# A graph network kernel: where its opening stores default columns, scatters factors and fetches edge fields

## The chip, the cores and the metric

The kernel runs on one core of a Trainium2 chip. The metric is the device time of one execution in microseconds, the median over several. The core has a matrix engine (TensorE, PE in the profile), a vector engine (VectorE, DVE), a scalar engine (ScalarE, ACT), a general engine (GpSimd, POOL) and a queue engine (SyncE, SP). All of them work from their own instruction queues and meet at semaphores; 16 DMA engines move data between HBM and the on-chip memory.

## The reference

There are 50,000 nodes with 256 features and 25,000 edges (`src`, `dst`, a weight, 64 attributes). Four blocks follow each other, each with a residual and a layer norm:

```
x = layernorm(x + L0(x))   # GCN over src with weights, degrees by src, two dense layers
x = layernorm(x + L1(x))   # attention over dst, 8 heads, with edge attributes
x = layernorm(x + L2(x))   # two attention convolutions with self loops, 4 heads
x = layernorm(x + L3(x))   # two residual GCN blocks (degrees by dst), one dense layer
```

For L0 an edge counts by weight x factor(src) x factor(dst), where a factor is 1/sqrt(degree), with a degree of 1 + the sum of the weights. A node without edges has the factor 1.

## The kernel before

The edges are padded to 128 x 196 (EP = 25,088) and the nodes to 128 x 392 (NP = 50,176), so each of the 128 partitions holds 196 edges or 392 nodes. Nodes go through the dense stages in 98 groups of 4 tiles (128 rows each), edges in 49 groups of 4 or 28 of 7. The program is a row of phases (`phase(...)`); each holds one block, in which every engine has its own list of work, and ends when all engines are done; after it a short block clears the phase's semaphores.

The phases up to the first attention are these.

- `sort()` sorts edge numbers by `dst` and by `src` on DVE (a bitonic network, with TensorE turning the array over for the wide steps). SP loads the keys first; GpSimd makes a table of pairs (`dst`, weight) in edge order meanwhile.
- `marks()` makes for both orders the flags and indices: `edge_idx` (which edge stands at a sorted place), `scatter_idx` (the node, where a place is the last of its node, else far out of bounds), and so on. It also fills the node table `node_tab_d` with each node's own number.
- `opening()` is one block with six pieces of work. `weights` loads and combines the weight matrices. `edge_table` makes the edge fields in edge order (8 attention terms from the attributes by 14 steps of 7 matmuls, `src`, weight) and stores them as `edge_fields`, 64 bytes an edge. `projection` multiplies all nodes by one matrix and stores rows of 264 words in `xw`: 256 features, and 8 more columns, in which the first holds the default row number of a sum, the second the factor 1.0, the rest zero. `fetch_table` fetches, by 196 indirect DMAs of 128 rows each, the pairs in `src` order and then the fields in `dst` order. `degrees` sums weights over equal nodes for both orders, by scans on DVE with two turns of a few rows on TensorE (`Totals.tensor_turns`) and a root on ACT. `scatter_nodes` writes, by 196 indirect DMAs, row number and factor of each `src` node into the extra columns of `xw`.
- `sum_edges("sum0", ...)` gathers rows of `xw` by edge and sums them by `src` node.
- `first_pass()` takes all nodes through L0, the norms, and L1 and L2 as for nodes without edges. GpSimd gathers each node's sum row there (4 indirect DMAs a group) and adds a bias (`add_bias`), and between them runs `locate`: in the first 49 groups it scatters 4 times a group the edge slot of each target node into `node_tab_d`, and from then on it fetches for each edge, with 28 batches of 7 indirect DMAs, the slot of its source node (`loc`).
- `second_pass()` does L3 for all nodes as without edges. Then `project_edges`, `attention` and `sum_edges("sum1", ...)` do L1 for the edges, and `slot_pass("gat_in", ...)` norms and projects the 25,088 edge slots in 49 groups. On GpSimd gat_in has only `add_bias`, after TensorE has turned a group and before SP stores it. `loc` is first read by the phase after gat_in.

The order within an engine's list is the order in which it works. In `opening()` GpSimd does the pairs, waits for the stored fields table, fetches the fields, waits for the projection's stores (`p_stored`), and then scatters the factors. TensorE does the weight products, the 14 steps of the edge table, the projection, and then the turns of `degrees`. ACT does the loads for the edge table, the projection's copies, and then the two roots. DVE does the weights, the edge table, the `src` degrees, and the `dst` degrees.

Of the kernel before, what the change touches and what calls it, by code (L numbers as in the profile page):

```python
# [100 lines left out]
def build(nc, a, out):  # L101
    with ExitStack() as whole:
# [91 lines left out]
        def weights(ph, made, ps_ww, ps_r, ps_c):  # L194
# [19 lines left out]
            products = ph.sem("products")  # L214
# [58 lines left out]
            def dve_part(dve):  # L273
# [11 lines left out]


# [15 lines left out]
                dve.wait_ge(products, 1)  # L302
                st.then(nc.vector.tensor_copy(ww1[:, :, :], ps_ww[:, :, 0:D]))
                dve.wait_ge(products, 2)
                st.then(nc.vector.tensor_tensor(mlp_bias[:, :], ps_c[:, 0:2], b1_col[:, :], ALU.add))
                dve.wait_ge(products, 3)
                st.then(nc.vector.tensor_copy(c6_all[:, :], ps_r[:, 0, 0:D]))
                st.then(nc.vector.tensor_copy(c7_all[:, :], ps_r[:, 1, 0:D]))
# [21 lines left out]
            return sp_part, pe_part, dve_part  # L330


        def edge_table(ph, ps):
# [3 lines left out]
            at = ph.sb("at", [P, 2, GE, P])  # L337
            fields = ph.sb("fields", [P, ET, 16], I32)
            loaded, at_landed, at_used = ph.sem("loaded"), [ph.sem("at0"), ph.sem("at1")], ph.sem("at_used")
# [5 lines left out]
            def moves(sp):  # L345
                for dst, src in ((src_i, "src"), (ew, "edge_weight")):
                    sp.dma_start(dst[:, :], a[src].rearrange("(p t) -> p t", p=P)).then_inc(loaded, 16)
                with sp.Fori(0, groups // 2) as k:
                    for s in range(2):

                        sp.wait_ge(at_used, 2 * k + s + 1)
                        sp.dma_start(at[:, s, :, :], attr[:, bass.ds((2 * k + s) * GE, GE), :]).then_inc(at_landed[s], 16)
# [7 lines left out]
            def pe_part(pe):  # L360
                pe.sem_inc(at_used, 2)
                with pe.Fori(0, groups // 2) as k:
                    for s in range(2):
                        pe.wait_ge(at_landed[s], 16 * (k + 1))

                        pe.wait_ge(taken, 2 * k + s)
                        for j in range(GE):
                            last = nc.tensor.matmul(ps[:, s, j * 16:j * 16 + 16], at[:, s, j, :], v_e[:, :],
                                                    start=True, stop=True)
                            if j == GE - 1:  # L370
                                last.then_inc(terms, 1)
                        pe.wait_ge(terms, 2 * k + s + 1)
                        pe.sem_inc(at_used, 1)
                pe.wait_ge(taken, groups + 1)

            def dve_part(dve):
# [6 lines left out]
                with dve.Fori(0, groups // 2) as k:  # L383
                    for s in range(2):
                        dve.wait_ge(terms, 2 * k + s + 1)
                        nc.vector.tensor_copy(
                            fields[:, bass.ds((2 * k + s) * 2 * GE, 2 * GE), 0:AUX].bitcast(F32),
                            ps[:, s, 0:GE * 16].rearrange("p (t h) -> p t h", h=AUX)).then_inc(taken, 1)

            return moves, pe_part, dve_part, all_written  # L390


        def sort():
            with phase("sort") as ph:
# [6 lines left out]
                pair_loaded, paired, pair_stored = ph.sem("pair_loaded"), ph.sem("paired"), ph.sem("pair_stored")  # L401
                turned = ph.ps("turned", [P, 2 * SW])
# [38 lines left out]
                def _(sp):  # L441
# [24 lines left out]
                    sp.wait_ge(stored, 96)  # L466

# [151 lines left out]
        def locate(ph, t):  # L619

            row = ph.sb("slot_row", [P, ET, 2], I32)
            loc2 = ph.sb("loc2", [P, ET, 2], I32)
            numbered, moved = ph.sem("slot_numbered"), ph.sem("loc_moved")
# [3 lines left out]
            fetch_step, fetch_end = fetch_table(ph, "loc", node_tab_d[:, :], t["gather_idx"], loc2)  # L627
            rounds = 2 * half
# [14 lines left out]
            def step(pool, n):  # L643
                if n < half:
                    scatter(pool, n)
                elif (n - half) % 2 == 0 and (n - half) // 2 < ET // 7:
                    if n == half:
                        for b in range(7):
                            pool.wait_ge(written[b], 16 * ET // 7)
                    fetch_step(pool, (n - half) // 4, (n - half) // 2 % 2)  # L650

            def end(pool):
                for n in range((rounds - half + 1) // 2, ET // 7):
                    fetch_step(pool, n // 2, n % 2)
                fetch_end(pool)
                nc.gpsimd.tensor_copy(t["loc"][:, :], loc2[:, :, 0]).then_inc(moved, 1)
                pool.wait_ge(moved, 1)

            return begin, step, end, rounds

        def projection(ph, ps_t, ps_h, made):
# [4 lines left out]
            rows = ph.sb("rows", [P, 2, GN, RW])  # L666
            landed = [ph.sem(f"x_landed{b}") for b in range(4)]
            turned, flat, half_made, taken, preset = (ph.sem(n) for n in ("turned", "flat", "half_made", "taken", "preset"))
# [8 lines left out]
            def sp_part(sp):  # L677
# [15 lines left out]
            def pe_part(pe):  # L693
# [24 lines left out]
                in_slots(pe, NG, [(turn, 0), (product, 1)], 4)  # L718

            def act_part(act):  # L720
# [16 lines left out]
                act.wait_ge(preset, 3)  # L737
                in_slots(act, NG, [(flatten, 0), (take, 1)], 4)

            def pool_part(pool):  # L740
                nc.gpsimd.memset(rows[:, :, :, D].bitcast(I32), DEFAULT_ROW).then_inc(preset, 1)
                nc.gpsimd.memset(rows[:, :, :, D + 1], 1.0).then_inc(preset, 1)
                nc.gpsimd.memset(rows[:, :, :, D + 2:RW], 0.0).then_inc(preset, 1)

            def stored_all(eng):
                for b in range(2):
                    eng.wait_ge(stored[b], 16 * (NG // 2))

            return sp_part, pe_part, act_part, pool_part, stored_all


        def opening(pairs, fields):

            with phase("weights") as ph_w, phase("fields") as ph_e, phase("project") as ph_p, phase("degs") as ph_d:
# [3 lines left out]
                pairs_in, fields_in = ph_d.sem("pairs_in"), ph_d.sem("fields_in")  # L758
                pairs_step, pairs_end = fetch_table(ph_w, "pairs", edge_pair[:, :], order[SRC]["edge_idx"], pairs, pairs_in)
                w_sp, w_pe, w_dve = weights(ph_w, made, ps_t[0], ps_t[1], ps_h[:, 0, :])  # L760
                e_moves, e_pe, e_dve, e_written = edge_table(ph_e, ps_t[0])
                fields_step, fields_end = fetch_table(ph_e, "fields", edge_fields[:, :], order[DST]["edge_idx"], fields, fields_in)
                p_sp, p_pe, p_act, p_pool, p_stored = projection(ph_p, ps_t, ps_h, made)
                d_pe, d_act, d_dve = degrees(ph_d, (SRC, DST))
                s_dve, s_pool = scatter_nodes(ph_d)
                ph_w.clear_at_end()
                ph_e.clear_at_end()
                ph_p.clear_at_end()
                block = ph_d.block()
# [17 lines left out]
                @block.scalar  # L787
                def _(act):
                    e_moves(act)
                    p_act(act)  # L790
                    d_act(act, SRC)
                    d_act(act, DST)

                @block.tensor
                def _(pe):
                    w_pe(pe)
                    pe.wait_ge(made, 1)
                    e_pe(pe)
                    p_pe(pe)
                    d_pe(pe)  # L800

                @block.vector
                def _(dve):
# [5 lines left out]
                    dve.wait_ge(fields_in, 1)  # L809
# [3 lines left out]
        class Totals:  # L813
# [12 lines left out]
            def tensor_turns(self, pe, count, only_back=0):  # L826

                h = self.heads
                for n in range(0, 2 * count, 2):
# [56 lines left out]
        def degrees(ph, turns):  # L886
# [8 lines left out]
            def pe_part(pe):  # L895
                tot.tensor_turns(pe, 2 * len(turns))

# [26 lines left out]
            return pe_part, act_part, dve_part  # L924
# [480 lines left out]
        def first_pass():  # L1405

            U = 6
            with phase("first") as ph:
# [20 lines left out]
                loc_begin, loc_step, loc_end, loc_rounds = locate(ph, order[DST])  # L1429
# [46 lines left out]
                def _(pool):  # L1476
# [10 lines left out]
                    def find(k, u):  # L1487
                        loc_step(pool, group(k, u))
# [6 lines left out]
                    loc_begin(pool)  # L1495
                    straight(NG, [(gather, 0), (find, 0), (add_bias, 7)], U)
                    loc_end(pool)
# [786 lines left out]
```

## Time and profile before

| | us |
|---|---|
| median of 3 runs | 8622.51 (8582.19 to 8623.18) |
| profiled execution | 8590.78 |
| its span | 8589.0 |
| PE / DVE / ACT / POOL busy | 5250.4 / 4840.2 / 3705.6 / 4211.8 |
| mean granted TensorE clock | 0.814 of 2.4 GHz |

Busy times say little here, since the phases follow one another: each has its own engine or DMA that ends it. In the rows below, POOL's DMA_INDIRECT is the issue of one indirect DMA; x196 is one pass over all edges. What stands in brackets behind a row, or behind the bar of a grouped row, is idle time of the engine ahead of it and what ended that. A q behind an engine's name is its queue, which issues DMAs or waits.

### The profile page before, as it was taken

Reading aid. Unit: us, or ns where it says so; the run is one execution under the profiler, and the core shown is the slowest. Engines: PE = TensorE matmul, PEld = TensorE weight load, DVE = VectorE, ACT = ScalarE, POOL = GpSimd, SP = SyncE. Lnnn points to the kernel's source line nnn. Section 1 sums busy time; section 2 is a strip of 40 time slices with the busy share of each in tenths; the row PEclk is TensorE's granted clock in tenths of the full one; section 3 lists DMA queues with packets and bytes.
Section 4 is the critical chain, followed back from the end, with each engine's and each line's share of the span. In section 5 each row is a group of like instructions: output and inputs, shape, how many; then the busy total and the mean of one; then the engine's idle time right before and its main releaser. Section 6 shows DMA issues by size and latency. Waiting matters only on the chain. (4 is left out here: it accounts for less than half of the span.)

```text
span 8589.0 us, 105522 instructions
## 1 busy us (share of the span) xinstructions
PE 5250.4 (61%) x26204; PEld 4183.8 (49%) x26204; DVE 4840.2 (56%) x12539; ACT 3705.6 (43%) x7706; POOL 4211.8 (49%) x3512
## 2 busy tenths in 40 slices
PE   1893008999999899999889507300900284086077
PEld 0783006777777688888767406200800152054044
DVE  6100137877777677777711476227506794385388
ACT  0352026777888655555522106300600385264233
POOL 1775768666666355555477303540071124502677
PEclk9896559999999999999988659755955587597588
DMA  1572166666777455555455378747965785697586
GB/s 47 182 252 93 56 197 201 230 218 226 242 239 239 173 194 191 190 192 195 159 183 195 126 248 307 241 150 250 343 202 177 271 322 201 213 346 243 193 315 248
DMA packets 623021, 1823.89 MB, mean 212 GB/s; under 512 B 104876, under 2 KB 240306, under 8 KB 622606
## 3 DMA queue, kind: packets, MB, share of 16 engines
q1 hardware_dynamic: 494398, 1558.12, 51.4%
q0 software_dynamic: 126016, 255.86, 10.8%
q10 hardware_dynamic: 2448, 8.23, 0.3%
q8 instruction: 46, 0.75, 0.0%
q14 instruction: 113, 0.93, 0.0%
HBM read 945.66 MB, written 884.01 MB: 213 GB/s over the span
## 5 line engine op out<-in xcount | busy, mean ns | idle before, releaser
L1787 PE MATMUL second_ps_h<-w,second_t 128*128 128x256 f32 x3136 | 712.1, 380 | 14.3 <-ACT second_t L1849 6.7
L1787 PEld LDWEIGHTS second_ps_h<-w,second_t 128*128 128x128 f32 x3136 | 581.8, 190 | 89.1 <-issue 9.4
L1483 POOL DMA_INDIRECT first_got<-sums,first_xw_in x392 | 430.0, 1097 | 360.1 <-PE first_ps_t L1509 247.1
L1762 POOL TENSOR_TENSOR second_x<-second_h3a_out,b_all 128x1024 f32<-128x1024 f32 x98 | 232.3, 2370 | 654.2 <-DVE second_x L1898 609.3
L1071 DVE SCALAR_TENSOR_TENSOR sum_run<-sum_run,not_first_d,sum_rows 128x256 f32<-128x256 f32 x588 | 285.0, 485 | 355.7 <-ACT sum_rows L1032 283.7
L1085 PE MATMUL sum_carry<-sum_run,carry_mat_d 128*128 128x256 f32 x6 | 3.7, 715 | 745.6 <-DVEq L1074 745.6
L1544 PE MATMUL first_ps_h<-w,first_zt 128*128 128x256 f32 x1568 | 453.0, 412 | 0.0
L989 POOL DMA_INDIRECT sum_rows<-h3b,loc x196 | 189.0, 964 | 477.5 <-DVEq L1042 418.0
L1555 PE MATMUL first_ps_h<-wa,first_at 128*128 128x264 f32 x1568 | 374.9, 393 | 48.8 <-DVE first_x_in L1668 41.4
L1787 PE MATMUL second_ps_h<-wp,second_tp 128*128 128x256 f32 x1568 | 363.5, 385 | 43.2 <-DVE second_h3a_out L1876 37.6
L1567 PE MATMUL first_ps_h<-wb,first_bt 128*128 128x264 f32 x1568 | 365.5, 386 | 6.3 <-ACT first_h2a_out L1628 5.0
L1085 PEld LDWEIGHTS sum_carry<-sum_run,carry_mat_d 128*128 128x128 f32 x6 | 1.5, 313 | 746.5 <-DVEq L1074 746.5
L713 PE MATMUL project_ps_h<-ww,project_vt 128*128 128x256 f32 x1568 | 354.6, 379 | 0.7 <-ACT project_vt L726 0.7
L1555 PEld LDWEIGHTS first_ps_h<-wa,first_at 128*128 128x128 f32 x1568 | 294.7, 193 | 104.0 <-issue 37.3
L1787 PEld LDWEIGHTS second_ps_h<-wp,second_tp 128*128 128x128 f32 x1568 | 291.1, 190 | 98.8 <-issue 46.0
L1108 POOL DMA_INDIRECT gat_f_rows<-h2b,loc x196 | 185.8, 948 | 297.7 <-PEq L1091 238.2
L831 PE MATMUL gat_a_own_ends_turned<-ident,gat_a_own_ends 128*8 128x128 f32 x2 | 0.7, 374 | 535.7 <-DVEq L840 535.7
L1085 PE MATMUL sum_carry<-sum_run,carry_mat_s 128*128 128x256 f32 x2 | 1.2, 714 | 518.8 <-DVEq L1074 518.8
L1032 ACT ACTIVATE sum_rows<-sum_rows,weight_d 128x256 f32<-128x256 f32 x392 | 162.3, 494 | 356.8 <-DMA sum_rows<-h3a,loc 178.6
L1567 PEld LDWEIGHTS first_ps_h<-wb,first_bt 128*128 128x128 f32 x1568 | 290.3, 190 | 51.9 <-issue 7.3
L713 PEld LDWEIGHTS project_ps_h<-ww,project_vt 128*128 128x128 f32 x1568 | 290.4, 190 | 36.6 <-ACT project_vt L726 1.1
L1544 PEld LDWEIGHTS first_ps_h<-w,first_zt 128*128 128x128 f32 x1568 | 270.8, 192 | 69.8 <-issue 2.0
(428 smaller groups left out, 16827.7 us busy)
## 6 DMA issues: line engine op xcount, KB each, us to landing
sums<-sum_run SPq DMA_DIRECT2D x112, 896.0 KB, 4.0
x<-first_x_out SPq DMA_DIRECT2D x196, 512.0 KB, 6.8
xw<-project_rows SPq DMA_DIRECT2D x98, 528.0 KB, 3.0
first_xw_in<-xw SPq DMA_DIRECT2D x98, 528.0 KB, 4.8
h2a<-first_h2a_out SPq DMA_DIRECT2D x98, 528.0 KB, 7.9
h2b<-first_h2b_out SPq DMA_DIRECT2D x98, 528.0 KB, 6.2
project_x<-in_x SPq DMA_DIRECT2D x98, 512.0 KB
first_x_in<-in_x SPq DMA_DIRECT2D x98, 512.0 KB, 6.0
```

What stands on the lines that cost most here:

```text
L713: last = nc.tensor.matmul(ps_h[:, half, j * D:(j + 1) * D], vt[:, s, c, tile * P:(tile + 1) * P], ww1[:, c, :], start=c == 0, stop=c == 1)
L989: nc.gpsimd.indirect_dma_start(out=rows[:, u, j, :], out_offset=None, in_=source, in_offset=bass.IndirectOffsetOnAxis(ap=index[:, c:c + 1] ...
L1032: last = nc.scalar.activation(rows[:, u, j, 0:D], rows[:, u, j, 0:D], ACT.Copy, scale=(weights_of[:, bass.ds(g * GE + j, 1)] if factor_col ...
L1071: st.then(nc.vector.scalar_tensor_tensor(run[:, s, j, :], prev, t["not_first"][:, bass.ds(g * GE + j, 1)], rows[:, u, j, 0:D], ALU.mult, A ...
L1085: nc.tensor.matmul(carry[:, 0:D], t["carry_mat"][:, :], run[:, 1, GE - 1, :], start=True, stop=True).then_inc(carried, 1)
L1108: nc.gpsimd.indirect_dma_start(out=rows[:, u, j, :], out_offset=None, in_=table, in_offset=bass.IndirectOffsetOnAxis(ap=t["loc"][:, c:c + ...
L1483: nc.gpsimd.indirect_dma_start(out=got[:, b, j, :], out_offset=None, in_=sums[:, :], in_offset=bass.IndirectOffsetOnAxis(ap=xw_in[:, b, j, ...
L1544: last = nc.tensor.matmul(ps_h[:, j, 0:D], zt[:, s, c, j * P:(j + 1) * P], w2[:, c, :], start=False, stop=c == 1)
L1555: last = nc.tensor.matmul(ps_h[:, j, 0:RW], at[:, s, c, j * P:(j + 1) * P], wa[:, c, :], start=c == 0, stop=c == 1)
L1567: last = nc.tensor.matmul(ps_h[:, j, 0:RW], bt[:, s, c, j * P:(j + 1) * P], wb[:, c, :], start=c == 0, stop=c == 1)
L1762: nc.gpsimd.tensor_tensor(x4[:, u, :, :], h3a_out[:, u % 2, :, :], b6_all[:, None, :].broadcast_to([P, GN, D]), ALU.add).then_inc(u6_done, 1)
L1787: last = nc.tensor.matmul(buf[:, j // 2, (j % 2) * D:(j % 2 + 1) * D], v[:, c, j * P:(j + 1) * P], w[:, c, :], start=c == 0, stop=c == 1)
```

## The change

Five things are changed.

- The default columns of `xw` are no longer part of the projection's rows. During the sort GpSimd fills a table `aux` of 128 x 392 x 8 words, and ACT stores it into the 8 extra columns by one DMA (pieces of 32 bytes); the sort's block ends when it has landed. The projection stores only 256 words a row.
- In the opening GpSimd goes from the pairs straight to the factor scatter. It waits neither for the projection's stores nor for fields.
- TensorE starts the projection as soon as its matrix is made (DVE makes that one first), does the edge table's 14 steps between groups 4 and 17 of it, and the `src` degrees' turns after groups 50 and 51; ACT does the root after group 54. The edge attributes are loaded by one DMA of 6.4 MB.
- In the first pass the fields fetch by targets takes the place of the fetch of `loc`; a phase of its own after it, `edge_degrees`, does the `dst` degrees.
- `loc` is fetched in gat_in: GpSimd issues 4 indirect DMAs ahead of each of its 49 bias additions.

```diff
@@ weights @@
+                dve.wait_ge(products, 1)
+                st.then(nc.vector.tensor_copy(ww1[:, :, :], ps_ww[:, :, 0:D]))
...
+                dve.sem_inc(ww1_made, 1)
...
-                dve.wait_ge(products, 1)
-                st.then(nc.vector.tensor_copy(ww1[:, :, :], ps_ww[:, :, 0:D]))
@@ edge_table @@
+                sp.dma_start(at[:, :, :], attr[:, :, :]).then_inc(at_landed, 16)
...
+            def pe_step(pe, n):
+                pe.wait_ge(at_landed, 16)
+
+                pe.wait_ge(taken, n)
+                for j in range(GE):
+                    last = nc.tensor.matmul(ps[n % 2][:, j * 16:j * 16 + 16], at[:, n * GE + j, :], v_e[:, :], start=True, stop=True)
+                last.then_inc(terms, 1)
@@ sort @@
+                    nc.gpsimd.memset(aux[:, :, 0].bitcast(I32), DEFAULT_ROW).then_inc(aux_set, 1)
+                    nc.gpsimd.memset(aux[:, :, 1], 1.0).then_inc(aux_set, 1)
+                    nc.gpsimd.memset(aux[:, :, 2:AUX], 0.0).then_inc(aux_set, 1)
...
+                @block.scalar
+                def _(act):
+                    act.wait_ge(aux_set, 3)
+                    act.dma_start(xw.rearrange("(p t) c -> p t c", p=P)[:, :, D:RW], aux[:, :, :]).then_inc(aux_stored, 16)
+                    act.wait_ge(aux_stored, 16)
@@ locate -> place_slots, find_slots @@
-            fetch_step, fetch_end = fetch_table(ph, "loc", node_tab_d[:, :], t["gather_idx"], loc2)
+            fetch_step, fetch_end = fetch_table(ph, "fields", edge_fields[:, :], t["edge_idx"], fields)
...
-                    if n == half:
-                        for b in range(7):
-                            pool.wait_ge(written[b], 16 * ET // 7)
...
+        def find_slots(ph, t):
...
+            def step(pool, n):
+                if n >= 7:
+                    pool.wait_ge(landed[n % 7], 16 * batch * (n // 7))
+                for c in range(n * batch, (n + 1) * batch):
+                    nc.gpsimd.indirect_dma_start(
+                        out=loc2[:, c, :], out_offset=None, in_=node_tab_d[:, :],
+                        in_offset=bass.IndirectOffsetOnAxis(ap=t["gather_idx"][:, c:c + 1], axis=0)).then_inc(landed[n % 7], 16)
@@ projection @@
-                    sp.dma_start(spread_over(xw)[:, bass.ds(g * GN, GN), :], rows[:, u % 2, :, :]).then_inc(stored[u % 2], 16)
+                    sp.dma_start(spread_over(xw)[:, bass.ds(g * GN, GN), 0:D], rows[:, u % 2, :, :]).then_inc(stored[u % 2], 16)
...
-                in_slots(pe, NG, [(turn, 0), (product, 1)], 4)
+                straight(NG, [(turn, 0), (product, 1), (between, 1)], 4)
@@ opening @@
+                first_turn, root_at = 50, 54
                 @block.gpsimd
                 def _(pool):
-                    p_pool(pool)
                     straight(EG, [(lambda k, u: pairs_step(pool, k, u), 0)])
                     pairs_end(pool)
-                    e_written(pool)
-                    straight(EG, [(lambda k, u: fields_step(pool, k, u), 0)])
-                    fields_end(pool)
-                    p_stored(pool)
                     s_pool(pool)
...
+                        if g == 24:
+                            e_out(act)
+                        if g == root_at:
+                            d_act(act, SRC)
...
+                        if g == 4:
+                            pe.wait_ge(made, 1)
+                        if 4 <= g < 4 + e_steps:
+                            e_pe(pe, g - 4)
+                        if first_turn <= g < first_turn + 2:
+                            totals.tensor_turns(pe, 1, first=g - first_turn)
...
-                    dve.wait_ge(fields_in, 1)
+        def edge_degrees(fields):
...
+                    totals.tensor_turns(pe, 2)
...
+                    d_act(act, DST)
...
+                    d_dve(dve, DST, fields, 8, 9)
@@ first_pass @@
-                    straight(NG, [(gather, 0), (find, 0), (add_bias, 7)], U)
+                    straight(NG, [(gather, 0), (place, 0), (add_bias, 7)], U)
@@ slot_pass @@
-                        in_slots(pool, SG, [(add_bias, 0)], U)
+                        straight(SG, [(lambda k, u: find_step(pool, U * k + u), 0), (add_bias, 0)], U)
+                        find_end(pool)
@@ the order of phases @@
         sum_edges("sum0", SRC, xw[:, :], src["gather_idx"], src["weight"], 0, factor_col=D + 1)
         early.close()
-        first_pass()
+        with phase("fetched") as ph:
+            fields = ph.sb("fields", [P, ET, 16], I32)
+            first_pass(fields)
+            edge_degrees(fields)
         second_pass()
```

## Rows read from the trace of the kernel before

**Rows 1.** Windows by stage: us; busy us (x instructions) of each engine; granted clock; DMA share; GB/s
```profile
187.00:210.00 23.00, 0.00 (x0) 0.00 (x0) 0.00 (x0) 0.00 (x0) 16.95 (x21) 1.00 0.87 188
244.00:300.00 56.00, 45.29 (x202) 44.05 (x203) 7.03 (x17) 0.00 (x0) 42.28 (x46) 0.50 0.45 120
440.00:690.00 250.00, 250.00 (x1389) 223.33 (x1388) 0.22 (x2) 128.19 (x174) 184.51 (x196) 1.00 0.78 252
736.00:1001.00 265.00, 1.27 (x4) 0.52 (x4) 8.77 (x22) 0.37 (x1) 193.93 (x196) 0.50 0.02 1
5131.00:5475.00 344.00, 249.31 (x1176) 204.36 (x1176) 202.02 (x588) 219.47 (x491) 117.13 (x49) 0.92 0.82 301
```

**Rows 2.** Single source lines: duration ns min/median/max, then first and last start
```profile
L607 POOL DMA_INDIRECT fetched_pairs<-edge_pair,edge_idx_s x196: 943/947/1158, 188.1 to 433.4; - x196
L607 POOL DMA_INDIRECT fetched_fields<-edge_fields,edge_idx_d x196: 941/947/957, 439.2 to 683.0; - x196
L945 POOL DMA_INDIRECT xw<-degs_val,scatter_idx_s x196: 983/985/1554, 736.4 to 988.7; - x196
L989 POOL DMA_INDIRECT sum_rows<-xw,gather_idx_s x196: 942/949/1170, 1003.0 to 1248.9; - x196
```

**Rows 3.** Timeline of DVE around 730 us: start, duration, instruction, idle before it
```profile
726.18 0.06 DVE L845 MEMSET degs_rows<- 1x1 f32 x1 [285.93 <-PE degs_ends_turned L831]
...
735.15 0.27 DVE L935 COPY degs_val<-dis_s 128x196 f32<-128x196 f32 x1
735.33 0.33 DVE L906 COPY weight_d<-fetched_fields 128x196 f32<-128x196 f32 x1
...
747.30 0.36 DVE L919 TENSOR_TENSOR dis_d<-degs_root,degs_pos 128x196 f32<-128x196 f32 x1
```

**Rows 4.** Timeline of the sort and of the weight loads
```profile
1.22 0.74 POOL L434 MEMSET sort_pair<- 128x784 int32 x1
1.81 6.45 SPq L448 DMA_DIRECT2D sort_keys<-in_dst  x1
...
18.15 0.43 DVE L483 TENSOR_SCALAR sort_keys<-sort_keys 128x512 int32<-128x512 int32 x1 [16.74 <-issue]
...
154.05 0.32 SPq L459 DMA_DIRECT2D sorted_words<-sort_words  x1
...
196.50 2.27 SPq L247 DMA_DIRECT2D weights_b_col<-in_L_b  x2
```

**Rows 5.** PE and DVE in the opening: three timeline rows, one source line
```profile
215.71 1.03 PE L269 MATMUL project_ps_t<-weights_w7t,weights_ln_cols 128*128 128x256 f32 x4
225.90 0.69 DVE L303 COPY ww<-project_ps_t 128x512 f32<-128x512 f32 x1
247.29 3.17 PE L368 MATMUL project_ps_t<-v_e,fields_at 128*128 128x16 f32 x14 [30.56 <-DMA fields_at<-in_edge_attr_pairs]
L713 PE MATMUL project_ps_h<-ww,project_vt x1568: 379/379/483, 303.2 to 725.6; 128*128 128x256 f32 x196
```

**Rows 6.** Timeline where one phase follows another (attention, sum1)
```profile
4917.10 1.79 DVE L1200 TENSOR_TENSOR gat_w<-att_alpha,att_top 128x1568 f32<-128x1568 f32 x1
4920.28 2.50 SPq L1010 DMA_DIRECT2D sum_rows<-edge_rows  x4
```

**Rows 7.** The stage gat_in: its source line on POOL, and one of its waits
```profile
L1973 POOL TENSOR_TENSOR gat_in_out_x<-gat_in_out_x,gat_all x49: 2340/2354/3057, 5144.2 to 5461.6; 128x1024 f32<-128x1024 f32 x49
ACT gat_in_out_x L1395 <- DMA x_in<-gat_in_out_x: 88.9, 47, 4.4
```

**Rows 8.** Groups of instructions on POOL: busy us, mean ns, idle before
```profile
L607 POOL DMA_INDIRECT first_loc<-node_tab_d,gather_idx_d x196 | 211.3, 1078 | 59.6 <-issue 59.3 <-DMA first_loc<-node_tab_d,gather_idx_d 0.3
L607 POOL DMA_INDIRECT fetched_fields<-edge_fields,edge_idx_d x196 | 185.4, 946 | 64.2 <-issue 59.5 <-DMA fetched_pairs<-edge_pair,edge_idx_s 4.8
```

**Rows 9.** Timeline of POOL in gcn_out, one round and the start of the next
```profile
8308.72 2.34 POOL L1969 TENSOR_TENSOR gcn_out_in_agg<-gcn_out_in_agg,gcn_out_in_h 128x1024 f32<-128x1024 f32 x1 [1.59 <-DMA gcn_out_in_agg<-sums]
...
8316.10 2.38 POOL L1969 TENSOR_TENSOR gcn_out_in_agg<-gcn_out_in_agg,gcn_out_in_h 128x1024 f32<-128x1024 f32 x1
```

More of the change, by code:

```diff
@@ L347, in moves, with table_out @@
                     sp.dma_start(dst[:, :], a[src].rearrange("(p t) -> p t", p=P)).then_inc(loaded, 16)
[L348 to L352, printed above, removed]
+                sp.dma_start(at[:, :, :], attr[:, :, :]).then_inc(at_landed, 16)
+            def table_out(sp):
                 sp.wait_ge(filled, 2)
@@ L358, in all_written @@
                 eng.wait_ge(written, 16)
[L360 to L374, printed above, removed]
+            def pe_step(pe, n):
[4 more added lines that the diff above has]
+                last.then_inc(terms, 1)
             def dve_part(dve):
@@ L382, in dve_part @@
                 dve.sem_inc(taken, 1)
[L383 to L390, printed above, removed]
+                for n in range(groups):
+                    dve.wait_ge(terms, n + 1)
+                    nc.vector.tensor_copy(
+                        fields[:, n * 2 * GE:(n + 1) * 2 * GE, 0:AUX].bitcast(F32),
+                        ps[n % 2][:, 0:GE * 16].rearrange("p (t h) -> p t h", h=AUX)).then_inc(taken, 1)
+            return moves, table_out, pe_step, groups, dve_part, all_written
         def sort():
@@ L646, in step, with end @@
                 elif (n - half) % 2 == 0 and (n - half) // 2 < ET // 7:
[L647 to L649 removed]
                     fetch_step(pool, (n - half) // 4, (n - half) // 2 % 2)
             def end(pool):
[L653 removed]
+                for n in range((2 * half - half + 1) // 2, ET // 7):
                     fetch_step(pool, n // 2, n % 2)
                 fetch_end(pool)
+                for b in range(7):
+                    pool.wait_ge(written[b], 16 * ET // 7)
+            return begin, step, end
+        def find_slots(ph, t):
+            loc2 = ph.sb("loc2", [P, ET, 2], I32)
+            moved = ph.sem("loc_moved")
+            landed = [ph.gather_sem(f"loc_landed{b}") for b in range(7)]
+            batch = 4
+            def step(pool, n):
[5 more added lines that the diff above has]
+                        in_offset=bass.IndirectOffsetOnAxis(ap=t["gather_idx"][:, c:c + 1], axis=0)).then_inc(landed[n % 7], 16)
+            def end(pool):
+                for b in range(7):
+                    pool.wait_ge(landed[b], 16 * ET // 7)
                 nc.gpsimd.tensor_copy(t["loc"][:, :], loc2[:, :, 0]).then_inc(moved, 1)
                 pool.wait_ge(moved, 1)
[L659 removed]
+            return step, end
         def projection(ph, ps_t, ps_h, made):
@@ L735, in take, with opening @@
                                              ps_h[:, half, :].rearrange("p (j d) -> p j d", j=2), ACT.Copy).then_inc(taken, 1)
[L737 to L754, printed above, removed]
+                straight(NG, [(flatten, 0), (take, 1), (between, 1)], 4)
+            return sp_part, pe_part, act_part
+        def opening(pairs):
+            with phase("weights") as ph_w, phase("project") as ph_p, phase("degs") as ph_d, phase("fields") as ph_e:
                 ps_t = [ph_p.ps(f"ps_t{b}", [P, 2, GN * P]) for b in range(2)]
@@ L808, in _ @@
                     s_dve(dve)
-                    dve.wait_ge(fields_in, 1)
+        def edge_degrees(fields):
+            with phase("dst_degs") as ph:
+                totals, d_act, d_dve = degrees(ph, (DST,))
+                block = ph.block()
+                @block.tensor
+                def _(pe):
+                    totals.tensor_turns(pe, 2)
+                @block.scalar
+                def _(act):
+                    d_act(act, DST)
+                @block.vector
+                def _(dve):
                     d_dve(dve, DST, fields, 8, 9)
@@ L824, in __init__, with tensor_turns @@
                 self.n = 0
-            def tensor_turns(self, pe, count, only_back=0):
+            def tensor_turns(self, pe, count, only_back=0, first=0):
                 h = self.heads
-                for n in range(0, 2 * count, 2):
+                for n in range(2 * first, 2 * (first + count), 2):
                     pe.wait_ge(self.asked, n + 1)
@@ L2200, in build @@
         dst, src = order
-        with phase("fetched") as ph:
-            opening(ph.sb("pairs", [P, ET, 4], I32), ph.sb("fields", [P, ET, 16], I32))
+        with phase("pairs") as ph:
+            opening(ph.sb("pairs", [P, ET, 4], I32))
         sum_edges("sum0", SRC, xw[:, :], src["gather_idx"], src["weight"], 0, factor_col=D + 1)
         early.close()
-        first_pass()
+        with phase("fetched") as ph:
+            fields = ph.sb("fields", [P, ET, 16], I32)
+            first_pass(fields)
+            edge_degrees(fields)
         second_pass()
```

81 lines of the change are left out of this document (40 added, 41 removed).

## The prediction

> **What bounds the kernel now.** I read the windows by stage first, then the start and end of every GpSimd line, then the waits of the stages that the change touches. The program is a row of phases with a barrier between them, so a saving inside a phase counts only where that phase's last work ends sooner. In the opening TensorE is busy all the time while the projection runs (250 of 250 us), and then 265 us pass in which only GpSimd works, at a DMA share of 0.02 [rows 1]. The GpSimd lines say why: the phase is three passes of 196 indirect DMAs in a row, the pairs (188.1 to 434), the fields (439.2 to 684) and the factor scatter (736.4 to 990), and the sum that follows starts at 1003.0 [rows 2]. The scatter is late twice over: DVE had asked for its first turn at 440 (726.18 less 285.93 idle) and got it when TensorE had finished the projection [rows 3], and the fields stand ahead of it in GpSimd's queue. So the chain of the opening is GpSimd's queue, and one pass of it (196 x 1.25 = 245 us) and a 46 us hole can go.
>
> **The sort (default columns).** Added: three memsets, by the one memset row near them (784 elements, 0.74 us) some 3 us for 3,136, so the store goes out at about 4.5 us; 50,176 pieces of 32 bytes, 1.6 MB, on ACT's DMA queue. The sort's compare chain, 18.15 to 154.05, covers it [rows 4]. Both ends for the store: the scatter moved 25,088 pieces of 8 bytes into the same columns at share 0.02 of 265 us, 5.3 us of all engines [rows 1], so 50,176 would take 11 us and their bytes 6 us at 252 GB/s: 17 us. Two loads of 128 pieces of 8 bytes held SP for 2.27 us [rows 4], 8.9 ns a piece: 445 us. I take the scatter's end, because it writes the same columns, while those loads were queued behind eighteen others at share 0.87 [rows 1]: hidden. Not hidden is what it does to the key loads that the sort waits for at its start; SP already stood 6.45 us at one of them [rows 4]. I take 5 us, ends 0 (they pass by) and the store's own 17 us.
>
> The Trainium skill (DMA: Bandwidth & Descriptors, Specifications) says that pieces under 512 bytes fall short of line rate, since the engine then reads, modifies and writes. The scatter's share shows no such price at 8 bytes; by the rule the store lies nearer its dear end, which is the slow rival below.
>
> **The opening.** Removed from GpSimd's queue ahead of the scatter: 196 fetches (245 us with their wait) and the wait for the projection's stores. The scatter now waits for DVE alone, and DVE for two turns on TensorE after groups 50 and 51 and a root on ACT after group 54. When is that?
> - TensorE's weight products end at 216.7 and DVE's four copies, the first of which takes 0.69 [rows 5], now come at once: 219. But the edge attributes are now one 6.4 MB load beside the weight loads, which already hold the DMAs at 0.87 [rows 1]; between 0 and 25 us (6.4 MB at 252 GB/s) I take 12: 231.
> - At group 4 TensorE waits for the rest of the weights, ready at 244 before, now 12 later and some 5 later again, because DVE waits for TensorE's products first: 261, a stall of a few us.
> - 98 groups took 422.4 us, 4.31 each [rows 5]. The 46 groups up to the first turn take 198 us, and the 14 edge steps laid between them 14 matmul instructions each: 3.17 us at granted clock 0.50 [rows 1, 5], at full clock between 1.6 and 3.17; I take 2.2, 31 us. The first turn stands at 490.
> - From there to the scatter's values 9.0 us passed before [rows 3]; now four groups (17 us) lie in it, partly beside it. I take 25 (ends 13 and 26): 515.
> - 196 scatters at 1.294 us [rows 2] end at 769, and the 13.3 us from there to the sum's first gather [rows 2] stay: 782 instead of 1003, **-220 us**.
>
> Everything fast (start 219, steps 1.6, no stall) gives 487 and -249; everything slow (start 244, a stall of 8, steps 3.17, and every scatter stretched by the 0.13 us that fetches cost more in the first pass [rows 8]) gives 546 and about -165. The projection itself ends near 690, covered by the scatter; 80 us of slack, 0.8 us a group, would have to go before it ended the phase. Its stores go out in 512 pieces of 1 KB instead of 128 of 4 KB: free at share 0.78 beside a saturated TensorE [rows 1]. What is late next is the turn after group 50, for GpSimd has the pairs at 440.
>
> **First pass.** 196 fetches of 64 bytes take the place of 196 of 8 bytes in the same slots. Per fetch the larger rows cost 946 ns in the opening, the smaller 1,078 here [rows 8], so size isn't what costs: 0, ends -2 and +10.
>
> **New phase for the target degrees.** The DVE chain ran from 735.33 to 747.66 at the end of the opening, under the scatter [rows 3]; now nothing covers it. 12.3 us, and a phase change, 1.4 us from the last DVE work to the first DMA of the next phase [rows 6]: 13.7; with a slower TensorE in it I take **+15**, ends 13 and 24.
>
> **gat_in (slots found).** Before, the 49 bias additions start 6.61 us apart (5144.2 to 5461.6, 48 steps), and ACT waits 47 times for the store of what they made (88.9 us) [rows 7]: GpSimd lies on that stage's loop. Four fetches now stand ahead of every addition. In gcn_out GpSimd does four scatters and one addition a round without a gap in 7.38 us [rows 9]; four fetches at 1.25 and 2.39 give 7.4. I take 7.5: 48 x 0.89 = **+42 us**. Ends: 7.38 with a shorter tail, +30; fetches stretched as in the first pass (0.13 each) and by the DMA share of 0.82 here [rows 1], 8.2 a round, +76.
>
> A GpSimd fetch took 946 ns beside an idle DVE and 1,078 beside the first pass's DVE work [rows 8]. The Trainium skill (SBUF — State Buffer, Who interferes with whom) explains such a gap by a port pair that DVE and GpSimd hold in turn and whole; the trace agrees where both work. By the undisturbed row the round is 7.4, by the disturbed one 7.9, 24 us more over the stage.
>
> **Sum.** +5 - 220 + 0 + 15 + 42 = -158. The profiled execution took 8590.8 us (span 8589.0): 8433. The median of the three runs is 31.7 us above it and they spread over 41 us, so on their level the sum is 8464. I name 8450, between the two.
>
> **The rivals.**
> - *The store comes out of the sort's cover in part.* For: its pieces are shorter than those of any other direct store here, and it starts just when the keys are being loaded. Against: the scatter's 0.02. At 4 ns a piece it ends at 205, 50 us after the compare chain; keys held for the whole of a 60 us store cost about the same. 8450 + 50 = 8500.
> - *The scatter starts late or runs slow beside the projection, or gat_in's rounds are stretched.* For: TensorE has no idle time into which the edge steps fit, GpSimd's issues were stretched in the first pass. Against: fetches beside the same projection kept 946 ns. The slow ends: 8450 + 55 = 8505, with gat_in at its dear end 8540.
> - *Slower: the store sets the end of the sort.* The sort's phase waits for it. At 8.9 ns a piece it ends at 450 instead of 158: +292, so 8740. It decides from 6.2 ns a piece on (a store of 312 us), where it eats the whole 158. For: the only row of short direct transfers. Against: that row is mostly queueing.
> - *The change doesn't do what it says:* the opening still ends with the projection's stores. That takes 80 us of extra projection; the gain then falls under 60 us net. Against: TensorE's pace was 4.31 throughout.
>
> **How the numbers follow.** Forecast 0.66 (its own range 8405 to 8490), store partly out of cover 0.13, late scatter or stretched gat_in 0.12, slow store 0.05, no gain or little 0.04. 0.5% is 43 us, about what runs of this kernel can tell from no change. The first three cases are faster by more than that nearly throughout, so faster 0.89, same 0.05, slower 0.06. The range runs from 8400 (the fast end of the opening with gat_in at its cheap end, 8382 to 8414 on the two levels) to 8540.
>
> **What would show it.** Sort: the last compare step within 10 us of 154 and the next phase's first DMA within 15 us of 160. Opening: scatter starting between 490 and 545 at 1.29 to 1.37 us each, the sum's first gather near 782, projection over before the scatter. A new DVE-only stretch of some 15 us after the first pass, whose length stays within 10 us. In gat_in, additions 7.4 to 8.0 us apart and no GpSimd wait for TensorE worth naming. The prediction is wrong if the sort's phase ends after 200, if the scatter starts after 560, or if gat_in grows by more than 80 us.

## The result, and where the time went

The changed kernel takes 8541.5 us (median of 4 runs, 8540.6 to 8549.8) against 8622.9 before (8582.2 to 8625.6): a ratio of 0.9917, 95 % interval 0.9891 to 0.9943. It is faster, but by much less than forecast: 81 us between the medians and 50 us between the two profiled executions (8590.78 and 8540.62), where the sum gave 158. The forecast was 8450 with a range of 8400 to 8540; the measured time lies above it.

The table is read from the start and end of each stage in the two traces, and compared with the terms of the sum.

| part | read from | before, us | after, us | change | forecast |
|---|---|---|---|---|---|
| sort | first POOL work of `marks` | 160.4 | 161.4 | +1 | +5 |
| opening, without that | sum0's first gather | 1003.0 | 785.3 | -219 | -220 |
| first pass | ACT's first to last instruction | 1612.9 | 1691.9 | +79 | 0 (-2 to +10) |
| target degrees | ACT's last there to PE's first in the second pass | 14.5 | 27.8 | +13 | +15 |
| gat_in | its first addition to the next stage's first fetch | 334.5 | 408.4 | +74 | +42 (30 to 76) |

The five make -52; the profiled executions differ by 50. Two terms are off by 30 us and more: the first pass, which lies far outside its ends, and gat_in, which lies at the dear end of its own.

Windows by stage of the changed kernel (columns as in [rows 1]): the opening ahead of the scatter, the scatter, the first pass, the target degrees, gat_in. The last line is the first pass of the kernel before.

```profile
440.00:516.00 76.00, 74.66 (x415) 66.09 (x414) 4.74 (x15) 38.08 (x52) 0.00 (x0) 1.00 0.70 235
520.00:772.00 252.00, 179.66 (x991) 160.05 (x989) 0.00 (x0) 91.79 (x125) 192.43 (x196) 0.87 0.54 172
1079.00:2771.00 1692.00, 1509.51 (x7440) 1169.94 (x7440) 1241.01 (x3914) 1259.56 (x2842) 1074.01 (x874) 0.96 0.65 215
2782.00:2798.00 16.00, 1.27 (x4) 0.51 (x4) 8.86 (x23) 0.37 (x1) 0.00 (x0) 0.50 0.13 40
5004.00:5425.00 421.00, 277.94 (x1176) 223.13 (x1176) 221.78 (x588) 217.58 (x491) 342.29 (x246) 0.85 0.70 247
```
```profile
1297.00:2910.00 1613.00, 1487.66 (x7441) 1154.71 (x7440) 1245.05 (x3914) 1258.50 (x2842) 1073.49 (x875) 0.99 0.69 225
```

What was a stretch in which only GpSimd worked [rows 1, fourth line] is now one in which TensorE works 180 of 252 us beside the scatter: the overlap that the change was forecast to make is there. In the first pass ACT, DVE and GpSimd do the same work in the same busy time as before, and yet the stage is 79 us longer: something waits.

Source lines of POOL in the changed kernel, answering to [rows 2, 7] (duration ns min/median/max, first and last start), and DVE's first turn, answering to [rows 3]:

```profile
L610 POOL DMA_INDIRECT pairs_pairs<-edge_pair,edge_idx_s x196: 940/944/1161, 189.5 to 434.2; - x196
L979 POOL DMA_INDIRECT xw<-degs_val,scatter_idx_s x196: 982/982/1022, 520.2 to 771.2; - x196
L1023 POOL DMA_INDIRECT sum_rows<-xw,gather_idx_s x196: 942/946/1199, 785.3 to 1031.2; - x196
L2009 POOL TENSOR_TENSOR gat_in_out_x<-gat_in_out_x,gat_all x49: 2347/2360/3019, 5016.7 to 5404.9; 128x1024 f32<-128x1024 f32 x49
```
```profile
494.93 0.06 DVE L882 MEMSET degs_rows<- 1x1 f32 x1 [54.94 <-PE degs_ends_turned L868]
```

The opening came out as worked out: pairs, no fields pass, the first turn at 494.9 (490 forecast), the scatter from 520.2 (515), the gather at 785.3 (782).

Where the first pass lost its time is seen in the timeline of ACT and DVE at a loop-back of the changed kernel (start, duration, instruction, idle before it):

```profile
2003.30 0.39 ACT L1671 ACTIVATE first_h2b_out<-first_ps_h 128x264 f32<-128x264 f32 x1 [0.50 <-PE first_ps_h L1601]
2008.68 0.67 ACT L1415 ACTIVATE first_ln_sd<-first_ln_mv,eps 128x4 f32<-128x4 f32 x3 [4.99 <-issue]
...
2009.01 0.18 DVE L1421 RECIPROCAL first_ln_rs<-first_ln_sd 128x4 f32<-128x4 f32 x1 [7.23 <-ACT first_ln_sd L1415]
```

In its waits over the stage (us in total, times, longest us):

```profile
ACT first_ln_sd L1415 <- issue: 59.0, 12, 5.4
```

And in what one of the two queues that load instructions moved during the stage (packets, MB, share), in the changed kernel and then in the kernel before (the other queue moved 13 and 12 packets):

```profile
q14 instruction: 88, 0.72, 0.2%
```
```profile
q14 instruction: 30, 0.25, 0.1%
```

ACT's list there is a loop of six groups a turn, of which 13 turns are made. At each of the 12 loop-backs (the jumps from the loop's end to its start) ACT stands for about 5 us, and "issue" says that it waits for no other engine and no data. In the kernel before there is no such wait. The trace has the jump itself: here ACT issues it at 2003.4, and its next instruction of any kind follows at 2008.6. The changed kernel loads 58 more instruction packets of 8 KB in this stage, about five a turn, four of them here between 2001 and 2014 us. DVE then waits 7.2 us for ACT's root, and TensorE for DVE. Windows ahead of that loop-back, in it, behind it and later:

```profile
1990.00:2003.00 13.00, 13.00 (x70) 10.67 (x70) 10.64 (x32) 10.73 (x23) 6.30 (x6) 1.00 0.71 225
2003.00:2009.00 6.00, 5.52 (x25) 3.47 (x24) 0.00 (x0) 0.71 (x3) 4.47 (x6) 1.00 0.99 390
2009.00:2022.00 13.00, 6.22 (x27) 5.00 (x25) 11.99 (x32) 9.26 (x20) 9.83 (x7) 0.74 0.23 70
2022.00:2040.00 18.00, 17.52 (x93) 14.02 (x92) 13.15 (x43) 13.94 (x32) 4.07 (x4) 1.00 0.59 195
```

TensorE runs on for some microseconds, is then busy 6.2 of 13 us, and its granted clock is 0.74 in that window, between its levels of 2.4 and 1.2 GHz. So 59 us of stalls became 79 us of stage: the same 7,440 matmuls cost 1509.5 busy us instead of 1487.7 at a mean clock of 0.96 instead of 0.99.

Why should ACT load its loop again? The change took ACT's projection out of a loop and wrote it out group by group (`straight` in place of `in_slots`). ACT's instructions ahead of the first pass's loop grew from 531 to 946, counted in the built programs without their plain jumps. The loop itself is the same 278 instructions. Theory A: it now lies in another place in the code, where a turn does not stay loaded. Theory B: the 64-byte rows, or the wait that was moved behind them, cost the time.

### The profile page after: what moved, and what is told of

Its sections match the earlier page's. It is cut to its first block and busy times, and to the rows that moved or that the text cites. A ratio compares the mean times of both kernels' runs of the same rounds, so it can differ in the third digit from the quotient of the medians.

```text
span 8538.8 us, 104857 instructions
## 1 busy us (share of the span) xinstructions
PE 5299.2 (62%) x26204; PEld 4211.2 (49%) x26204; DVE 4858.6 (57%) x12539; ACT 3703.5 (43%) x7706; POOL 4251.9 (50%) x3512
## 5 line engine op out<-in xcount | busy, mean ns | idle before, releaser
L1589 PE MATMUL first_ps_h<-wa,first_at 128*128 128x264 f32 x1568 | 396.2, 409 | 103.7 <-DVE first_x_in L1702 96.5
L2084 PE MATMUL gat_in_ps_h<-wa,gat_in_vt 128*128 128x264 f32 x784 | 232.7, 461 | 124.0 <-ACT gat_in_out_h_out L2134 123.7
```

The lines of the kernel that those rows point to most:

```text
L1589: last = nc.tensor.matmul(ps_h[:, j, 0:RW], at[:, s, c, j * P:(j + 1) * P], wa[:, c, :], start=c == 0, stop=c == 1)
L2084: last = nc.tensor.matmul(ps_h[:, j, 0:width], vt[:, s, c, j * P:(j + 1) * P], weight[:, c, 0:width], start=bias is None and c == 0, stop= ...
```

## The experiments

Each ratio is to runs of the kernel before that were made beside the experiment (medians 8610.7 to 8615.9 us). It is estimated from all these runs, so it is not exactly the quotient of two medians.

**ACT's code moved, nothing else.** Waits that are already met are added to ACT's idle time in the sort.

```diff
 act.dma_start(xw..., aux[:, :, :]).then_inc(aux_stored, 16)
+for _ in range(64):
+    act.wait_ge(aux_set, 3)
 act.wait_ge(aux_stored, 16)
```

> The changed kernel, with 64 waits that are already met added to ACT's list during the sort (they become 32 instructions), so that all later code of ACT lies 32 instructions further on; nothing else. Theory A (code): the first pass grew because ACT's loop body there, 278 instructions, now lies so that it is fetched anew at each loop-back (12 stalls of about 5 us on ACT, each with four 8,192-byte instruction packets). Moved, the stalls are gone, the first pass falls from 1707 us to 1600-1630, the time from 8541 to 8435-8460. Theory B (the fetch): the 64-byte rows, or the wait that was moved behind the fetch, cost the time: the stalls may go, the time stays within 10 us of 8541.

Measured: 8461.8 us, ratio 0.9836 (0.9809 to 0.9863). The 12 stalls are gone (the next instruction follows the jump after 0.2 to 0.3 us), the first pass takes 1615.4 us, 2.5 more than before the change. The window of its first pass, and the instruction queue in it:

```profile
1077.00:2692.00 1615.00, 1485.93 (x7440) 1154.93 (x7440) 1250.83 (x3914) 1256.12 (x2842) 1078.95 (x873) 0.99 0.69 225
```
```profile
q14 instruction: 29, 0.24, 0.0%
```

Extra instructions made the kernel 80 us faster. Theory B falls: with the same 64-byte fetches the stage is as long as with the 8-byte ones.

**The same cause in the kernel before.**

```diff
+@block.scalar
+def _(act):
+    for _ in range(316):
+        act.wait_ge(numbered, 1)
```

> The kernel before, with already-met waits on ACT during the sort (some 160 instructions), which put the loop body of its first pass to the same place within 256 instructions as in the changed kernel (both start at number 178); it still fetches 8-byte slots there. Theory A: ACT now stalls 12 times for about 5 us at the loop-backs, and the first pass grows from 1628 us to 1690-1735: ratio to the kernel before 1.007 to 1.013. Theory B: no stall, ratio 0.998 to 1.002.

Measured: 8699.2 us, ratio 1.0106 (1.0078 to 1.0133); the first pass takes 1696.7 us. The kernel before can be made to stall in the same way (a wait of its first pass):

```profile
ACT first_ln_sd L1386 <- issue: 58.0, 12, 5.3
```

**The fetches of `loc` in the second pass.**

```diff
-straight(SG, [(lambda k, u: find_step(pool, U * k + u), 0), (add_bias, 0)], U)
+in_slots(pool, SG, [(add_bias, 0)], U)
...
-in_slots(pool, NG, [(bias6, 3), (bias7, 8), (bias_p, 9)], U)
+straight(NG, [(lambda k, u: find_step(pool, group(k, u)), 0), (bias6, 3), (bias7, 8), (bias_p, 9)], U)
```

> The changed kernel, with the 196 fetches of loc moved out of gat_in into the second pass (two ahead of each group's three additions on GpSimd, which waits 439 us there over 66 groups). Theory C (GpSimd's queue sets gat_in's round): gat_in goes back from 426 us to 350-355 and the second pass grows by 0-10 us: 8541 becomes 8465-8480. Theory D (the fetches cost wherever they stand, because they hold up DVE): the second pass grows by 30-75 us, the time stays above 8500.

Measured: 8485.9 us, ratio 0.9865 (0.9839 to 0.9891). The second pass is as long as without the fetches, its TensorE busy 1304.7 of 1361 us; they lie in GpSimd's waits there. gat_in falls from 408.4 to 354.8 us, still 20 above the 334.5 of before. That part of the expectation missed; its reason is in the last section. (The expectation counts the stage from 17 us earlier.) GpSimd waits for TensorE again, as its group of the addition shows (busy us, mean ns, idle before):

```profile
L2009 POOL TENSOR_TENSOR gat_in_out_x<-gat_in_out_x,gat_all 128x1024 f32<-128x1024 f32 x49 | 116.6, 2379 | 238.0 <-PE gat_in_ps_t L2071 238.0
```

**Both.**

> Both edits: ACT's code moved by 32 instructions and loc fetched in the second pass. If A and C hold and do not touch each other: 8360-8400 (about 8541 - 90 - 70). If only one holds, 8440-8480.

Measured: 8401.6 us, ratio 0.9772 (0.9742 to 0.9801): 140 us below the changed kernel, the two single gains (80 and 56) added. gat_in takes 332.3 us here. The times of this run and of the two single edits in the changed kernel lie 2 to 6 us above the ranges that were expected for them.

**The turns earlier, on top of both.** DVE had stood 54.9 us at its first turn.

```diff
-first_turn, root_at = 50, 54
+first_turn, root_at = 38, 41
```

> Both edits of before (code moved, loc in the second pass), and in the opening the two turns for the src degrees after groups 38 and 39 in place of 50 and 51, the root after 41 in place of 54. DVE had asked for the first turn at 440.0 and got it at 494.9. Theory E (the first turn sets the scatter, and GpSimd's scatter the end of the opening): the scatter starts at 462-470 in place of 517, the sum's first gather at 725-735 in place of 782, the time falls by 45-60 us, to about 8340-8355. Rival: the projection (over near 700) with its stores, now beside more of the scatter, ends the opening: gain under 25 us.

Measured: 8364.0 us, ratio 0.9708 (0.9687 to 0.9729). The scatter starts at 464.6, the sum's gather at 729.7, as expected; so the turn was what set the opening. Between the medians 38 us show and not 52, so the time missed the expected 8340 to 8355; in the profiled run gat_in took 356.5 us, 24 more than in the run with both edits. The source line of the scatter:

```profile
L981 POOL DMA_INDIRECT xw<-degs_val,scatter_idx_s x196: 982/982/1022, 464.6 to 715.6; - x196
```

**Four buffers for `x2` in gat_in**, with the wait for the store that frees one adjusted.

```diff
-turns = {n: 4 if n == "out" else 2 for n in stores}
+turns = {n: 4 if n == "out" or (kind == "gat_in" and n == "x2") else 2 for n in stores}
```

> The run with the early turns, and in gat_in four buffers in place of two for x2, which ACT writes, GpSimd adds to and SP stores. Theory F (with GpSimd's queue clear, the store of x2 sets gat_in's round, and its waits make the alternating gaps of 4.4 and 9.6 us): ACT's 85-105 us of waits for the store go, additions come 5.2-6.2 us apart, the stage falls by 20-60 us. Rival: TensorE's products and ACT's copies set the round: within 10 us of the run with the early turns.

Measured: 8348.2 us, ratio 0.9696 (0.9675 to 0.9717), 16 us below the run with the early turns, and the intervals overlap. These two are the fastest kernels here, 3 % below the one before. Theory F holds by half: ACT's wait for the store of `x2` is gone, but gat_in takes 338.6 us instead of 356.5, 18 less where 20 to 60 were expected, and through most of it the additions still come some 4.5 and 9.2 us apart in turn. So that wait did not make the alternating gaps. ACT's wait for the store of `h2a`, which still has two buffers, has come in its place (a wait of gat_in):

```profile
ACT gat_in_out_h_out L2136 <- DMA h2a<-gat_in_out_h_out: 73.2, 38, 2.7
```

**Is it ACT alone, and which places stall?** On DVE, whose loop of the first pass has 334 instructions:

```diff
+for _ in range(420):
+    dve.wait_ge(made, 1)
 dve.wait_ge(pairs_in, 1)
```

> The run with the early turns, with already-met waits on DVE in the opening (210 instructions), so that DVE's loop body of the first pass, 334 instructions, starts at number 146 within 256 in place of 192; ACT's stays where it does not stall. Theory G (code comes in blocks of 256 instructions of 64 bytes, two packets of 8,192 bytes each, of which an engine keeps two; a loop that lies across three is fetched anew at each loop-back, on any engine): DVE now stalls 12 times for about 5 us, the first pass grows from 1615 to 1680-1730 us, the time from 8364 to 8430-8480. Rival (it is ACT's alone): within 10 us of 8364.

Measured: 8423.2 us, ratio 0.9783 (0.9765 to 0.9801), 59 us above the run with the early turns; the first pass takes 1676.6 us instead of 1614.7. Both sizes lie a few us under the expected ones, the stalls are there, and so are the packets (a wait of the stage, and the queue in it):

```profile
DVE first_ln_rs L1425 <- issue: 71.0, 12, 6.3
```
```profile
q14 instruction: 89, 0.73, 0.1%
```

In the changed kernel again, ACT's code moved by 20 and by 236 instructions (40 and 472 waits in the sort):

> The changed kernel with ACT's code moved by 20 instructions: the loop body starts at number 198 within 256 (178 stalled; 210 and 19 did not). By theory G 278 instructions lie across three blocks at 21 of 256 starts, in one row, and 178 is one of them: with 198 there is no stall (unless 178 is the first of the 21), first pass near 1615 us. Rival (the place matters in some other way, for instance whether the number is near a multiple of 256): stalls stay.

> The changed kernel with ACT's code moved by 236 instructions: start at number 158 within 256, 20 ahead of the one that stalled. By theory G no stall (unless 178 is the last of the 21; of 198 and 158 at most one can stall), first pass near 1615 us, although more code lies ahead of it than in any other run. Rival (more code ahead costs more): stalls, 1690 us.

Measured: 8462.3 and 8468.5 us (one run each), no stall in either, first pass 1610.2 and 1613.1 us. More code ahead costs nothing; the place decides.

| loop of the first pass | number of its first instruction | the same within 256 | stalls |
|---|---|---|---|
| ACT, before | 531 | 19 | 0 |
| ACT, after, and the run with 236 more | 946, 1182 | 178, 158 | 12, 0 |
| ACT, moved by 32 and by 20 | 978, 966 | 210, 198 | 0, 0 |
| ACT, before with waits | 690 | 178 | 12 |
| DVE, before and after | 1238, 1216 | 214, 192 | 0, 0 |
| DVE, moved by 210 | 1426 | 146 | 12 |

All nine are in line with theory G. The starts 946 and 690 lie 256 apart, and both stall. It is the Trainium skill's rule (Runtime: NRT & Kernel Launch, Instruction fetch mechanics): most engines hold two blocks of 16 KiB, 256 instructions each, and a taken branch to a place outside them has to wait for a load. By it, as an estimate from that page's figures, a loop of 278 instructions lies across three blocks at 21 starts of 256, one of 334 at 77. The runs agree with the width (178 stalls, 158 and 198 don't, so on ACT it is under 40) without measuring it. Where the blocks begin the count doesn't tell, and why five packets of 8 KB are loaded a turn stays open.

## Why the prediction missed, by its own steps

- **The first pass (forecast 0, measured +79) is the step that failed.** It asked only what the 64-byte fetches cost in their slots. That answer was right: +2.5 us with the code moved, inside -2 to +10. What it left out is that the change also moves instructions: that ACT's projection is written out is in no term of the sum, as if code cost only the time in which it runs. The cost came due from 1378 us on, some 700 us behind that projection, in a stage of which ACT's list is unchanged: 12 stalls of 5 us and what they held up, 76 us by the run with the code moved (1691.9 against 1615.4). No rival held this mechanism.
- **gat_in (forecast +42, measured +74) was mis-sized, inside its ends of 30 and 76.** The mechanism is right: GpSimd's queue sets the round, and GpSimd never waits for TensorE but once. The round is 8.09 us where 7.5 was taken. POOL's timeline of one round:

```profile
5203.48 2.35 POOL L2009 TENSOR_TENSOR gat_in_out_x<-gat_in_out_x,gat_all 128x1024 f32<-128x1024 f32 x1
5205.99 1.84 POOL L671 DMA_INDIRECT gat_in_loc<-node_tab_d,gather_idx_d  x1 [0.16 <-issue]
5208.14 0.94 POOL L671 DMA_INDIRECT gat_in_loc<-node_tab_d,gather_idx_d  x1 [0.30 <-issue]
5209.39 0.94 POOL L671 DMA_INDIRECT gat_in_loc<-node_tab_d,gather_idx_d  x1 [0.30 <-issue]
5210.63 0.94 POOL L671 DMA_INDIRECT gat_in_loc<-node_tab_d,gather_idx_d  x1 [0.30 <-issue]
5211.59 2.36 POOL L2009 TENSOR_TENSOR gat_in_out_x<-gat_in_out_x,gat_all 128x1024 f32<-128x1024 f32 x1
```

  Three fetches cost the undisturbed 0.94 us, the one behind the addition 1.84 (so in 45 of 48 cases). With 0.94 there the round would be 7.2. So the row of gcn_out [rows 9] was a poor model: the disturbed price that the prediction weighed (7.9) was nearer, but it falls whole on one fetch and not on all four a little. Of the 74 us, the run with `loc` in the second pass gave back 54 and the run with both edits 75 (against the one with only the code moved, 407.1 us); the difference is gat_in's own rhythm, below.
- **The opening (-220, measured -219) held**, with a miss at its start: the weight products ended at 235.5, 19 us later than before [rows 5] where 12 were taken, so the projection began at 236.6 and not at 231. From there the steps were as worked out: a stall of 7.0 us at group 4, 258 us to the first turn (259 taken), 25 from the turn to the scatter (25), 1.286 us a scatter. The run with early turns shows that the step "what is late next is the turn" was right, and left 52 us. The two ends given for the scatter's start, 487 and 546, stand 5 and 8 us above what the terms named with them add up to; 520.2 lies inside either way.
- **The sort (+5, measured +1).** The store of the default columns took 49.3 us from issue to landing, three times the bound of 17 that was taken and far from the other of 445, all inside the sort (an issue: out<-in, queue, operation, KB, us to landing):

```profile
xw<-sort_aux ACTq DMA_DIRECT2D x1, 1568.0 KB, 49.3
```

  The slow rival needed 312. The rule that short pieces fall short of line rate (the Trainium skill, DMA: Bandwidth & Descriptors, Specifications) does show: 1.6 MB in 49 us are 33 GB/s. It decided nothing.
- **The target degrees (+15, measured +13)** held: 12.0 us of DVE work, 2781.8 to 2793.8, with nothing beside it.

The measured 8541 is close to the 8540 of the rival "late scatter, stretched gat_in", but only half of its reason applied: gat_in stood at its dear end, the scatter was not late. That the two numbers meet is luck. With the code moved, the same change takes 8461.8 us, inside the range.

That the medians differ by 81 us and the profiled executions by 50 comes from the runs of before: they lie 43 us apart, and the profiled one 32 below the median, while those of after lie 9 apart. The last section has what may be a part of the reason.

## What to carry to other kernels

When an edit writes out a loop on one engine, look at the later long loops of that engine (278 and 334 instructions here): idle time that ends in "issue" at the loop's first instruction, once a turn, together with packets on the instruction queue, means that the code is being loaded again, and a few idle instructions ahead of the loop can cure it. Before work is added to an engine that waits, find a stage where its waits are long in each round (GpSimd waited 439 us over 66 groups of the second pass, 6.6 a group, and two fetches a group went in for nothing; gat_in had 4.5 us a round before the change, and four fetches take 5.0). A stall on an engine with slack costs the whole chain behind it, and the granted clock of TensorE on top.

## What the runs showed of the hardware

- The place of code has a price: 12 loads of a loop cost 76 us in the changed kernel (1615.4 to 1691.9) and 84 in the kernel before (1612.9 to 1696.7) on ACT, and 62 on DVE (1614.7 to 1676.6).
- GpSimd and DVE hold each other up in gat_in, one operation at a time; this is read from the times below, and no run tests it by itself. DVE in the round shown above:

```profile
5204.63 1.23 DVE L1422 SCALAR_TENSOR_TENSOR gat_in_ln_nm<-gat_in_ln_mv,gat_in_ln_rs 128x4 f32<-128x4 f32 x1
5205.79 1.21 DVE L2176 TENSOR_TENSOR gat_in_r<-gat_in_in_agg,gat_in_in_x 128x1024 f32<-128x1024 f32 x1
```

  The small operation on 128x4 takes 1.23 us and ends at 5205.86, where GpSimd's addition ends (5205.83). Then DVE's sum runs for 1.21 us, and GpSimd's fetch issue beside it takes 0.90 longer. While DVE did its norm statistics, fetches kept 0.94. Over the stage the small operation takes 1.24 us on average, against 0.31 in the kernel before (groups of DVE in gat_in, busy us, mean ns, idle before; after, then before):

```profile
L1422 DVE SCALAR_TENSOR_TENSOR gat_in_ln_nm<-gat_in_ln_mv,gat_in_ln_rs 128x4 f32<-128x4 f32 x48 | 59.7, 1243 | 1.7
```
```profile
L1388 DVE SCALAR_TENSOR_TENSOR gat_in_ln_nm<-gat_in_ln_mv,gat_in_ln_rs 128x4 f32<-128x4 f32 x47 | 14.8, 314 | 1.6
```

  In the kernel before another small operation, the copy into `own_scores`, had the longer time instead: 0.80 us on average, where it takes 0.18 in the changed one.
- Without the fetches gat_in has two rhythms in the same code: additions 6.0 to 6.4 us apart, or 4.4 and 9.6 in turn, 14.0 a pair. The windows of gat_in in the run with both edits (mostly the even one) and in the one with `loc` moved alone (mostly the other):

```profile
4939.00:5254.00 315.00, 240.41 (x1146) 197.66 (x1147) 192.09 (x564) 211.09 (x475) 116.14 (x49) 0.94 0.83 305
```
```profile
5013.00:5352.00 339.00, 261.77 (x1151) 213.46 (x1150) 209.93 (x565) 212.14 (x476) 116.55 (x49) 0.87 0.76 284
```

  The same work takes 24 us more in the second, at a mean granted clock of 0.87 instead of 0.94. What sends a run into the one or the other stays open; four buffers for `x2` did not end it. DVE's small operation goes with it: 0.32 us on average in the run with both edits, 0.59 in the one with `loc` moved alone; which of the two causes the other is not shown. It may make a part of the spread between runs of one kernel, but only the profiled executions show their gaps, so that is not shown.
